# A graph layer with residual layer norm: adj loaded in stripes of eight whole rows, and multiplied 256 rows at a time

**Profile.** The page is one execution under the profiler, slowest core; times in us unless marked ns, Lnnn a source line. Parts: engine busy times, 40 slices in busy tenths (PEclk is TensorE's granted clock), DMA queues, the critical chain, the costliest instruction groups (busy, mean ns, idle before and its releaser), DMA issues.

```text
span 779.6 us, 7328 instructions
## 1 busy us (share of the span) xinstructions
PE 570.3 (73%) x2368; PEld 205.3 (26%) x2368; DVE 608.6 (78%) x435; ACT 23.1 (3%) x57; POOL 48.8 (6%) x90
## 2 busy tenths in 40 slices
PE   2957677868768786876887677687768778777755
PEld 2712222313213231321323122232222223222221
DVE  1657787887888788888888888887888888788665
ACT  1400000000000000000000000000000000000000
POOL 0000010010101001010000101001010100101002
PEclk9989989979898998989979988998997889998968
DMA  9999999999999999999999999999999999999990
GB/s 308 319 301 350 360 361 363 369 370 368 372 369 370 370 370 371 369 371 370 369 372 368 370 368 369 368 367 369 367 369 369 369 371 368 369 366 334 285 282 26
DMA packets 159406, 272.88 MB, mean 350 GB/s; under 512 B 9152, under 2 KB 33856, under 8 KB 159264
## 3 DMA queue, kind: packets, MB, share of 16 engines
q1 hardware_dynamic: 79360, 136.46, 51.9%
q10 hardware_dynamic: 79312, 134.27, 50.9%
q0 software_dynamic: 720, 1.97, 0.7%
HBM read 270.57 MB, written 2.10 MB: 350 GB/s over the span
## 4 chain that ended last, share of the span: by engine, by line
DMA 69%; DVE 14%; issue 8%; ACTq 6%; PE 2%; ACT 1%; DVEq 0%; POOLq 0%; POOL 0%
DMA raw<-in_adj_dram 69%; DVE trn L369 11%; ACTq L152 3%; DVE trn L354 2%; ACTq L159 2%; PE h_ps L248 1%; PE acc L236 1%; PE rows_ps L273 0%; PE acc L261 0%; ACT x_t L198 0%; DVEq L364 0%; ACT sum_t L212 0%; DVE sum_t L323 0%; ACT L198 0%; ACTq L191 0%
## 5 line engine op out<-in xcount | busy, mean ns | idle before, releaser
L369 DVE STREAM_TRANSPOSE trn<-raw 128x2048 f32<-128x2048 f32 x244 | 549.6, 2290 | 146.3 <-DMA raw<-in_adj_dram 146.3
L261 PE MATMUL acc<-trn,h 128*64 128x512 f32 x2048 | 519.4, 665 | 176.7 <-DVE trn L369 171.4
L261 PEld LDWEIGHTS acc<-trn,h 128*64 128x64 f32 x2048 | 157.0, 152 | 527.3 <-issue 306.9
L413 POOL TENSOR_TENSOR var_eps<-moments,eps 128x4 f32<-128x4 f32 x16 | 3.1, 191 | 715.0 <-DVE moments L339 715.0
L273 PE MATMUL rows_ps<-fold,sum_t 128*128 128x64 f32 x128 | 33.3, 406 | 12.0 <-DVE sum_t L323 12.0
L273 PEld LDWEIGHTS rows_ps<-fold,sum_t 128*128 128x128 f32 x128 | 31.1, 327 | 25.2 <-DVE sum_t L323 13.8
L212 ACT ACTIVATE sum_t<-acc,bias_col 128x512 f32<-128x512 f32 x16 | 11.0, 688 | 725.8 <-PE acc L261 349.2
L354 DVE STREAM_TRANSPOSE trn<-raw 128x2048 f32<-128x2048 f32 (+1 forms) x13 | 27.1, 2123 | 3.2 <-DMA raw<-in_adj_dram 3.2
L323 DVE TENSOR_TENSOR sum_t<-sum_t,x_t 64x256 f32<-64x256 f32 x32 | 12.8, 401 | 14.4 <-ACT sum_t L212 14.2
L236 PE MATMUL acc<-ident,trn 128*64 128x128 f32 x128 | 11.0, 344 | 13.9 <-DMA trn<-in_x_dram 9.4
L415 POOL TENSOR_TENSOR rstd<-var_eps,minus_half 128x4 f32<-128x4 f32 x16 | 16.6, 1040 | 1.3
(11 more groups left out here) (16 smaller groups left out, 4.2 us busy)
## 6 DMA issues: line engine op xcount, KB each, us to landing
raw<-in_adj_dram SPq DMA_DIRECT2D x244, 512.0 KB, 13.4
raw<-in_adj_dram ACTq DMA_DIRECT2D x244, 512.0 KB, 14.0
raw<-in_adj_dram SPq DMA_DIRECT2D x22, 256.0 KB, 10.5
raw<-in_adj_dram ACTq DMA_DIRECT2D x22, 256.0 KB, 10.7
trn<-in_x_dram SPq DMA_DIRECT2D x1, 2048.0 KB, 8.4
out_dram<-normed POOLq DMA_DIRECT2D x15, 128.0 KB, 5.6
raw<-in_adj_dram SPq DMA_DIRECT2D x4, 128.0 KB, 8.6
raw<-in_adj_dram ACTq DMA_DIRECT2D x4, 128.0 KB, 8.0
```

Of the source, the lines that this page charges most:

```text
L261: last = nc.tensor.matmul(acc[parity][e * F:(e + 1) * F, :], h[:, chunk, :], trn[:, k % TRN, c, :, :].rearrange("p s q -> p (s q)"), start ...
L369: nc.vector.transpose(trn[:, k % TRN, c:c + HC, g * US:(g + 1) * US, :], raw[:, u % RAW, :].rearrange("p (s c r) -> p c s r", s=US, r=SQ)[ ...
```

**Starting point.**

| what | value |
|---|---|
| median of 3 runs | 786.88 us (784.59 to 790.08) |
| the profiled execution's own span | 779.6 us |
| data moved | 272.88 MB, mean 350 GB/s |
| VectorE busy | 608.6 us (78%) |
| TensorE busy, matmuls | 570.3 us (73%) |
| GpSimd busy | 48.8 us (6%) |
| ScalarE busy | 23.1 us (3%) |
| chain that ended last | DMA 69%, VectorE 14%, issue 8%, ScalarE's queue 6% |

**Computes.**

```python
# x: (8192, 64), adj: (8192, 8192), W: (64, 64), b: (64,), all float32
h = x @ W
z = x + (adj @ h + b)
m = mean(z, axis=-1); v = var(z, axis=-1)
out = (z - m) / sqrt(v + 1e-5)
```

**Modification.** A unit is now 32 whole rows, 1 MB, loaded by four DMAs of 256 KB. Each DMA reads eight whole rows, which lie side by side in memory, and writes all 128 partitions, 2 KB each: partition `z*8 + i` gets sixteenth `z` of row `i`. `raw` still has four slots, now of 1 MB, 4 MB in all. One transpose of 2048 elements a partition turns a unit. A half of a block, 8 units or 256 rows, fills one of the two slots of `trn`; only when all 8 are turned does TensorE multiply, in 64 chunks of 256 moving columns, which it reads in runs of 8 elements, 32 elements apart. The finer lots of the last block are gone. In the first block SyncE's queue issues all the loads. GpSimd, not VectorE, adds x for all blocks but the last. ScalarE evacuates the block before after it has issued its loads for unit 5 of 16. TensorE turns the rows of the block before at the start of a block.

```diff
-    WIDTH = 512
-    PIECES = QUAD // WIDTH
-    UNITS = 2 * PIECES
+    HALF = ROWS // 2
+    UNITS = HALF // SQ
+    EIGHT = 8
+    OCT = SQ // EIGHT
+    WIDTH = QUAD // OCT
+    CPO = WIDTH // SQ
+    UPB = 2 * UNITS
...
-        raw = sb("raw", [P, RAW, US * WIDTH])
-        trn = sb("trn", [P, TRN, CPP, SUB, SQ])
+        raw = sb("raw", [P, RAW, QUAD])
+        trn = sb("trn", [P, 2, CPO, UNITS, OCT, SQ])
...
-        adj_v = adj.rearrange("(b g s q) (a k w) -> b a k g q s w", g=2, s=US, q=SQ, a=NQ, k=PIECES)
+        adj_v = adj.rearrange("(b u j i) (z w) -> b u j z i w", u=UPB, j=OCT, i=EIGHT, w=WIDTH)
...
-        def load_unit(eng, b, u, quadrants):
+        def load_unit(eng, b, u, bands):
             if not (isinstance(b, int) and b == 0 and u < RAW):
-                eng.wait_ge(half_ready, (b * UNITS + u - RAW + 1) * 2)
-            for a in quadrants:
...
-                    eng.dma_start(raw[at, u % RAW, :].rearrange("q (s w) -> q s w", w=WIDTH),
-                                  adj_v[b, a, u // 2, u % 2]).then_inc(unit_landed[u % RAW], 16)
+                eng.wait_ge(unit_turned, b * UPB + u - RAW + 1)
+            for j in bands:
+                eng.dma_start(raw[:, u % RAW, j * WIDTH:(j + 1) * WIDTH],
+                              adj_v[b, u, j]).then_inc(unit_landed[u % RAW], 16)
...
         # SyncE
-                for u in range(UNITS):
-                    load_unit(sp, b, u, (0, 1))
+                for u in range(UPB):
+                    load_unit(sp, b, u, (0, 1, 2, 3) if first else (0, 1))
...
         # ScalarE
             def evacuate(b, parity):
-                act.wait_ge(half_used, (b + 1) * PIECES * 2)
+                act.wait_ge(half_used, (b + 1) * 2)
...
+                if first:
+                    return
+                for u in range(UPB):
+                    load_unit(act, b, u, (2, 3))
+                    if u == 5:
                         evacuate(b - 1, 1 - parity)
...
         # TensorE
+            def multiply(parity, half):
+                for c in range(CHUNKS):
+                    e = c % 2
+                    last = nc.tensor.matmul(
+                        acc[parity][e * F:(e + 1) * F, half * HALF:(half + 1) * HALF], h[:, c, :],
+                        trn[:, half, c % CPO, :, :, (c // CPO) * EIGHT:(c // CPO + 1) * EIGHT].rearrange(
+                            "p s j i -> p (s j) i"),
+                        start=(c < 2), stop=(c >= CHUNKS - 2))
+                return last
...
+                if not first:
+                    to_rows(b - 1, 1 - parity, peeled)
                 if not peeled:
                     pe.wait_ge(sum_left, b - 1)
...
+                for half in range(2):
+                    pe.wait_ge(unit_turned, b * UPB + (half + 1) * UNITS)
+                    multiply(parity, half).then_inc(half_used, 1)
...
         # VectorE
+                for u in range(UPB):
+                    half, s = u // UNITS, u % UNITS
+                    dve.wait_ge(unit_landed[u % RAW], (b * (UPB // RAW) + u // RAW + 1) * 16 * OCT)
+                    if s == 0:
+                        if not first:
+                            dve.wait_ge(half_used, b * 2 + half - 1)
+                        elif half == 1:
+                            dve.wait_ge(x_transposed, GROUPS)
+                    nc.vector.transpose(
+                        trn[:, half, :, s, :, :].rearrange("p c j q -> p j c q"),
+                        raw[:, u % RAW, :].rearrange("p (j c r) -> p j c r", j=OCT, r=SQ)).then_inc(unit_turned, 1)
...
         # GpSimd
             for b in (0, 1):
+                add_x(pool, b, b)
                 normalise(b, b, True)
```

More of the change, by code:

```diff
@@ L28, in gnn_residual_layernorm @@
     BLOCKS = N // ROWS
-    SUB = ROWS // SQ
-    TILES = ROWS // P
-    WIDTH = 512
-    PIECES = QUAD // WIDTH
-    CPP = WIDTH // SQ
-    HC = CPP // 2
-    UNITS = 2 * PIECES
-    US = SUB // 2
-    RAW = 4
[L38 to L43, removed]
+    HALF = ROWS // 2
[5 more added lines that the diff above has]
+    UPB = 2 * UNITS
+    TILES = ROWS // P
+    RAW = 4
     XP = N // P
-    XB = ROWS // XP
     BPQ = BLOCKS // NQ
@@ L49, in gnn_residual_layernorm @@
     EPS = 1e-5
-    assert UNITS % RAW == 0 and PIECES % TRN == 0 and XP == 2 * SQ and CHUNKS == XP
+    LAST = BLOCKS - 1
+    assert UPB % RAW == 0 and XP == 2 * SQ and CHUNKS == XP
     ctx = ExitStack()
@@ L61, in sem @@
             return ctx.enter_context(nc.semaphore(name))
-        raw = sb("raw", [P, RAW, US * WIDTH])
-        trn = sb("trn", [P, TRN, CPP, SUB, SQ])
+        raw = sb("raw", [P, RAW, QUAD])
+        trn = sb("trn", [P, 2, CPO, UNITS, OCT, SQ])
         h = sb("h", [P, CHUNKS, F])
-        x_sb = trn[:, TRN - 1, HC:CPP, :, :].rearrange("p c s q -> p (c s q)").rearrange(
+        x_sb = trn[:, 1, 0:XP * F // (UNITS * OCT * SQ), :, :, :].rearrange("p c s j q -> p (c s j q)").rearrange(
             "p (m k) -> p m k", k=F)
@@ L96, in gnn_residual_layernorm @@
         unit_landed = [sem(f"unit_landed{i}") for i in range(RAW)]
-        lot_landed = {k: [sem(f"lot_landed{k}_{i}") for i in range(len(LOTS[k]))] for k in LOTS}
+        unit_turned = sem("unit_turned")
+        half_used = sem("half_used")
         consts_zeroed = sem("consts_zeroed")
@@ L103, in gnn_residual_layernorm @@
         h_ready = sem("h_ready")
-        half_ready = sem("half_ready")
-        half_used = sem("half_used")
         sum_left = sem("sum_left")
@@ L116, in gnn_residual_layernorm @@
         stored = [sem(f"stored{i}") for i in range(2)]
-        adj_v = adj.rearrange("(b g s q) (a k w) -> b a k g q s w", g=2, s=US, q=SQ, a=NQ, k=PIECES)
-        adj_parts = adj.rearrange("(b s q) (a j w) -> b a j q s w", s=SUB, q=SQ, a=NQ, w=PC * SQ)
+        adj_v = adj.rearrange("(b u j i) (z w) -> b u j z i w", u=UPB, j=OCT, i=EIGHT, w=WIDTH)
+        x_t_blocks = x_t[:, :, :, :].rearrange("k (b v) a r -> k b a v r", b=BPQ)
         out_v = out.rearrange("(b p t) k -> b p t k", b=BLOCKS, t=TILES)
-        x_t_blocks = x_t[:, :, :, :].rearrange("k (b v) a r -> k b a v r", b=BPQ)
-        LAST = BLOCKS - 1
         block = ctx.enter_context(nc.Block())
@@ L135, in over_blocks @@
                 body(b, b % 2, False)
-        def in_parts(b, k):
-            return isinstance(b, int) and b == LAST and k in LOTS
-        def load_unit(eng, b, u, quadrants):
+        def load_unit(eng, b, u, bands):
             if not (isinstance(b, int) and b == 0 and u < RAW):
-                eng.wait_ge(half_ready, (b * UNITS + u - RAW + 1) * 2)
-            for a in quadrants:
-                at = slice(a * SQ, (a + 1) * SQ)
-                if not in_parts(b, u // 2):
-                    eng.dma_start(raw[at, u % RAW, :].rearrange("q (s w) -> q s w", w=WIDTH),
-                                  adj_v[b, a, u // 2, u % 2]).then_inc(unit_landed[u % RAW], 16)
[L154 to L168, removed]
+                eng.wait_ge(unit_turned, b * UPB + u - RAW + 1)
+            for j in bands:
+                eng.dma_start(raw[:, u % RAW, j * WIDTH:(j + 1) * WIDTH],
+                              adj_v[b, u, j]).then_inc(unit_landed[u % RAW], 16)
         @block.sync
@@ L174, in body @@
             def body(b, parity, peeled):
-                for u in range(UNITS):
-                    load_unit(sp, b, u, (0, 1))
+                first = peeled and parity == 0
+                for u in range(UPB):
+                    load_unit(sp, b, u, (0, 1, 2, 3) if first else (0, 1))
             over_blocks(ENG.SP, body)
@@ L192, in _ @@
             act.dma_start(bias_col[0:F, :], bias.rearrange("(f a) -> f a", a=1)).then_inc(bias_landed, 16)
-            for u in range(RAW):
-                load_unit(act, 0, u, (2, 3))
             for g in range(GROUPS):
@@ L253, in _ @@
             pe.wait_ge(h_ready, GROUPS)
[L255 to L263, removed]
+            def multiply(parity, half):
[6 more added lines that the diff above has]
+                        start=(c < 2), stop=(c >= CHUNKS - 2))
                 return last
             def to_rows(b, parity, zeroth):
-                pe.wait_ge(sum_ready, b + 1)
+                pe.wait_ge(sum_ready, (b + 1) * 2)
                 if not zeroth:
@@ L279, in body, with add_x @@
                 first = peeled and parity == 0
+                if not first:
+                    to_rows(b - 1, 1 - parity, peeled)
                 if not peeled:
                     pe.wait_ge(sum_left, b - 1)
[L283 to L298, removed]
+                for half in range(2):
+                    pe.wait_ge(unit_turned, b * UPB + (half + 1) * UNITS)
+                    multiply(parity, half).then_inc(half_used, 1)
             over_blocks(ENG.PE, body)
             to_rows(LAST, LAST % 2, False)
+        def add_x(eng, b, parity):
+            eng.wait_ge(sum_left, b + 1)
+            for e in range(2):
+                at = slice(e * F, (e + 1) * F)
```

(15 more changed lines are left out.)

**Forecast.** Loads bound the kernel at a flat 370 GB/s; 786.9 us - 10 (last block's runs) + 13 (end) + 5 (waits on the way) = 795, less a little for better spread: 792 us, range 765 to 828.

**After the run.** Run time went up by 20.4%.

The kernel took 953.84 us (median of 4 runs, 946.43 to 955.15) against 788.48 us before: a ratio of 1.204, 95% interval 1.195 to 1.213. The forecast was 792 us, at most 828. All ratios here compare undisturbed executions alone, so a ratio can differ by a per cent or so from that of the two medians beside it.

What follows compares the result with a forecast made beforehand.

Steps and rivals of the forecast that it cites:

- the one on the stream: Loads of each half block: bytes and 2 KB runs stay, so 8.4 MB at 370 GB/s takes 22.7 us.
- risks on the slow side: Moving read or loads in every block: slow runs of 8 elements or ScalarE's wait give 820 us and over.
- runs of 8 elements slow the moving read: TensorE's matmuls: a risk that short runs slow their reading, ending at 820 us and over.
- ScalarE's wait: Evacuation until about 17 us into each block holds its loads: likeliest 0.3 us a block; as a risk, 2 us or more.
- The upside that it named: Load plateau: whole rows read and all partitions written lift 370 to about 385 GB/s, saving 28 us, ending near 765 us.
- Twice as many DMAs and completions: Loads throughout: twice as many DMAs cost perhaps a few us; contiguous reads over all partitions may give as much back.
- Half the bytes in flight: Load buffering on the way: 4 MB instead of 8, counted with ScalarE's wait in 5 us over 15 blocks.
- the burst of matmuls: TensorE in each half block: matmuls come in bursts of a whole half block, yet stay hidden.
- the matmuls of half a block: TensorE: 64 pairs at 0.213 us make 13.7 us, about 16.5 with some 5 us at the lower clock.
- The end of the kernel: After the last load: the last 2 us of matmuls become a whole half, 14 to 16 us, 13 us more.
- The gain of 9 to 10 us: Last block's last three pieces: 12.6 MB at 370 instead of about 290 GB/s, without 512 B runs, saves 9 to 10 us.

**Why the prediction was wrong.**

**The main cause: the form in which the loads' addresses are written.** Each DMA of the kernel after has a source whose 128 runs of 2 KB are 16 steps of 2 KB by 8 steps of a row. With the same eight rows read as 128 equal steps of 2 KB in the order of memory, and nothing else changed but which run lands in which partition, the kernel took 781.1 us instead of 953.8: 173 us less, more than the whole loss of 165 us. With the same change of form but no whole rows (one piece of each of 128 rows), it took 784.5 us in 128 equal steps and 943.6 us in 16 by 8. So the form decides in both pairs, and whether a DMA reads whole rows or pieces of 128 rows hardly matters. In the stretch from 15 to 45 us, where one queue loads, the bad form moves 275 GB/s and the good one 387, both with the DMA engines fully busy; over the whole kernel the average 2 KB packet takes 116 ns against 90 ns. The transposes wait 316.9 us for data with the one and 148.7 us with the other, and the end follows.

Loads to 32 partitions at a time from one queue gave a larger loss: 223 to 227 GB/s, with a median of 156 to 159 ns for a 2 KB packet. In the same stretch the packets of the bad form lie between, half of them at 115 to 135 ns, where the good form's median is 87; so the bad form is not simply that case again. The reading side is not excluded either: with other runs for each partition, the engines may also read other places at one time. A step of 32 KB from one partition to the next isn't slow by itself, as the variant at 784.5 us has it. No run changed the one side and kept the other.

**The step that failed** was the one on the stream: the bytes and the 2 KB runs stay, so the loads take 22.7 us a half block as before, at 370 GB/s, and the better spread over all partitions would if anything help. The kernel after ran at 270 to 340 GB/s, and a half block took 28.6 us. That is read from ScalarE's evacuations of block 0 and block 13, in the kernel before, the kernel after and the good form with whole rows (start us, length us, what, idle before):

```profile
90.43 0.69 ACT L212 ACTIVATE sum_t<-acc,bias_col 128x512 f32<-128x512 f32 x1 [56.41 <-PE acc L261]
686.29 0.69 ACT L212 ACTIVATE sum_t<-acc,bias_col 128x512 f32<-128x512 f32 x1 [44.78 <-DVE trn L369]
...
91.29 0.69 ACT L171 ACTIVATE sum_t<-acc,bias_col 128x512 f32<-128x512 f32 x1 [63.09 <-PE acc L215]
834.03 0.69 ACT L171 ACTIVATE sum_t<-acc,bias_col 128x512 f32<-128x512 f32 x1 [57.19 <-PE acc L215]
...
72.73 0.69 ACT L171 ACTIVATE sum_t<-acc,bias_col 128x512 f32<-128x512 f32 x1 [45.13 <-PE acc L215]
673.46 0.69 ACT L171 ACTIVATE sum_t<-acc,bias_col 128x512 f32<-128x512 f32 x1 [44.84 <-PE acc L215]
```

From one block to the next that is 45.8, 57.1 and 46.2 us. The 11.3 us more in each of these 13 blocks make 147 of the 165 us. The forecast counted run lengths and partitions reached, and took for granted that the form of the addresses costs nothing. Its risks on the slow side (runs of 8 elements slow the moving read; ScalarE's wait stops the loads) were both others than the real one. The upside that it named, 385 GB/s with 128 partitions written by each DMA, is there in part: the good form reaches 386 to 390 in its best slices, but averages 363 from 300 to 400 us, and took 781 us, not the 765 that were named for it. Its chain that ended last is TensorE 33%, DMA 28% and VectorE 28%: there the loads no longer set the time alone. In the form that the change has, the upside is lost.

**The rivals.** Twice as many DMAs and completions, "a few us" in the forecast: with the loads of the kernel before cut from 512 to 256 KB it took 810.9 us against 790.8, so about 20 us there (11 to 33 by the interval), with loads of 32 partitions; the good form has as many DMAs, and took 781. Half the bytes in flight, ScalarE's wait, the burst of matmuls and the moving runs of 8 are all in place in the two variants at 781 and 785 us, so none of them is behind the 165 us by itself.

**TensorE was right.** 16.5 us were forecast for the matmuls of half a block, hidden behind the loads. They took 16.58 and 15.76 us in two of them, and 16.74 us in the last, and the sum of busy time is 520.1 us against 519.4: runs of 8 elements, 32 apart, cost the moving read nothing that the trace shows. Timeline of the kernel after: start us, length us, what, idle before.

```profile
404.76 16.58 PE L215 MATMUL acc<-trn,h 128*64 128x256 f32 x128 [7.50 <-DVE trn L293]
...
421.39 0.69 ACT L171 ACTIVATE sum_t<-acc,bias_col 128x512 f32<-128x512 f32 x1 [52.89 <-PE acc L215]
421.60 46.31 ACTq L129 DMA_DIRECT2D raw<-in_adj_dram  x30
422.36 2.31 DVE L293 STREAM_TRANSPOSE trn<-raw 128x2048 f32<-128x2048 f32 x1 [0.85 <-DMA raw<-in_adj_dram]
...
428.27 2.31 DVE L293 STREAM_TRANSPOSE trn<-raw 128x2048 f32<-128x2048 f32 x1 [3.60 <-DMA raw<-in_adj_dram]
...
433.71 15.76 PE L215 MATMUL acc<-trn,h 128*64 128x256 f32 x128 [7.51 <-DVE trn L293]
```

**ScalarE's wait is there; what it costs is not shown.** The forecast put 0.3 us a block on it. ScalarE's loads resume only when the evacuation is done, at 421.60 us; the transpose that needs them then idles 3.60 us, where the usual wait is about 1 us. That is the delay of one transpose and not yet a loss, for the DMA engines stay fully busy (share 1.06 from 413 to 421.5 us and from 422 to 467 us), and the loads set the pace. In the good form one such wait is 3.00 us. What taking the wait away would bring was not tried.

**The end of the kernel was right as well.** 13 us more were forecast because a whole half block is multiplied after the last load. The chain of the kernel after, from its last transpose on (start us, length us, what):

```profile
924.35 2.32 DVE trn L293
926.68 0.04 issue
926.72 16.74 PE acc L215 x128
943.49 0.70 ACT sum_t L171
```

From the start of those matmuls to the end of the span it is 953.5 - 926.7 = 26.8 us; in the kernel before, where the last matmuls began at 768.2 us and took 2 us, it was 779.6 - 768.2 = 11.4 us. That is 15 us more. The gain of 9 to 10 us that was to pay for part of it, from having no 512 B runs in the last block, can't be read off here, as the slower loads cover it. Moving the addition of x to GpSimd costs nothing that shows: 713 ns each there against 401 ns on VectorE, in 30 instructions that VectorE doesn't wait for. TensorE waits longer for the sums, 40.5 us in all against 12.0, but GpSimd has 0% of the chain.

**What to carry to other kernels.**

When a load is rewritten, run length and partitions reached don't settle its rate: look at the form of both sides' address patterns as well. Here a source of 128 equal steps was fast and one of 16 by 8 steps was slow, with 128 partitions written in both; if the order of the data allows it, write the 128 equal steps. A full DMA share with fewer GB/s means that the packets got slower, not that orders are late; a stretch in which one queue loads alone shows it most plainly (387 against 275 GB/s here). If the computation needs the other order, time a kernel in which the addresses alone have that form, before building on it.

**What was not expected of the hardware.**

- The same 256 KB, read from the same place by one DMA into the same 128 partitions, moved at 387 or at 275 GB/s with one queue, depending on whether the source was 128 equal steps or 16 by 8.
- One queue with loads to 128 partitions in equal steps (387 GB/s) was faster than two queues with loads of 32 partitions each (323 GB/s in the same stretch of the kernel before, 370 at its plateau).
- One queue with loads of 32 partitions reached 223 to 227 GB/s. The kernel before hides this by keeping a queue on each half of the partitions; with less buffering and one queue silent at times, loads of that kind made it 979.5 us.
- Cutting 512 KB loads of 32 partitions into 256 KB cost about 20 us of 791 (11 to 33 by the interval).
